# Cross-attention with sixteen heads: the softmax sums folded to 64 partitions on VectorE, and multiplied with ones in four quarters of the TensorE array

## The chip, the cores and the metric

The kernel runs on one core of one Trainium2 chip. The metric is the time of one execution on the device, in microseconds (us). Before the change the median of three runs was 459.59 us (458.1 to 459.76).

## The reference, cut to what matters

```python
qh = (q @ W_qs).reshape(B, Lq, 16, 64)          # B 2, Lq 512, model width 256
kh = (k @ W_ks).reshape(B, 1024, 16, 64)        # k and v are the same context
vh = (v @ W_vs).reshape(B, 1024, 16, 64)
attn = jnp.einsum('bqhd,bkhd->bhqk', qh, kh) / 8
attn = jax.nn.softmax(attn, axis=-1)
out = jnp.einsum('bhqk,bkhd->bqhd', attn, vh).reshape(B, Lq, 1024)
x = out @ fc_w + fc_b + residual
... layer norm over the 256 columns of x
```

Everything is float32. The denominators of the softmax, the sums of the exponentials over the 1024 keys, are what the change works on.

## The kernel before, in words

The work is cut into 16 phases, n = 0 to 15: one phase is one pair of heads of one batch. In a phase the 1024 keys are eight chunks of 128. For each chunk TensorE writes the transposed scores of both heads into two PSUM banks (`scores`, L587), ScalarE takes the exponentials to SBUF (`exps`, L785, tile `probs`), TensorE multiplies them with the values (`times_v`, L602, which writes `heads`), and GpSimd (POOL in the profile) adds the chunk to a running sum in SBUF (`add_chunk`, L393, tile `ksum`, 128 partitions by 2 heads by 512 queries, seven adds in a phase). In the last phase VectorE does these adds (L983).

After the seventh add `ksum` still holds 128 partial sums for each query. In the next phase `denominators(n)` (L611) multiplies it with a tile of ones: one matrix product for each head, 128 partitions by 512 queries, with an output of 64 rows, so that the two heads fill one PSUM bank (`aux`). ScalarE copies the bank to `den` (`keep_denominators`, L770), VectorE turns it and takes reciprocals (`reciprocals`, L955 to L962), and GpSimd multiplies with them.

Ahead of a phase, the largest score of each query is found by sweeps: TensorE computes scores the other way round (`sweep`, L550, into two banks of `aux`), and VectorE reduces them (`pieces`, L903 for both banks at once, L910 for a bank at a time). Two sweeps stand around each pair of score chunks, a "left" one before it and a "right" one behind it, four of each in a phase. `join_max` and `turn_max` (L919, L927) end this, and a DMA spreads the result for the next phase.

Nothing is scheduled by a tool: each engine has a list of instructions in the order written, with waits on semaphores. The three banks of `aux` are handed out by a table (`uses_in_order`): each use names its banks, and TensorE, before it writes one, waits until the use before it has been read (`take`). LEFT is the banks (1, 0), RIGHT the banks (1, 2), SINGLE bank 2.

On TensorE a phase from 1 to 14 reads: left sweep 0, scores of chunks 0 and 1, right sweep 0, projections for phase n + 2, left sweep 1, scores of 2 and 3, right sweep 1, four `times_v` (in phase 1 an extra sweep among them), `denominators(n - 1)`, left sweep 2, scores of 4 and 5, right sweep 2, value and output projections, left sweep 3, and so on. On GpSimd it reads: normalise, a weight split (in some phases), add 1, a weight split, adds 2 and 3, `heads_lo` (L404), `split_wo` (L374, L376), adds 4 to 7. Add 2 waits for the exponentials of chunk 2.

Of the kernel before, what the change touches and what calls it, by code (L numbers as in the profile page):

```python
# [6 lines left out]
ALU = mybir.AluOpType  # L7
ACT = mybir.ActivationFunctionType
# [68 lines left out]
def uses_in_order():  # L77

    order = [(("turn", 0, g), (g % 3,)) for g in range(QT)]
    order += [(("q", 0), (1,)), (("turn", 0, 4), (2,)), (("turn", 0, 5), (0,))]  # L80
    order += [(("k", 0, 0), HEADS), (("k", 0, 1), (2,))]
    order += [(("v", 0, j), (j % 2,)) for j in range(QT)]
    order += [(("q", 1), (2,)), (("max", 0), (0,)), (("k", 1, 0), HEADS)]
    for n in range(PHASES):
        def swept(place, r, banks, n=n):
            return [(("sweep", s), banks) for s in SWEEP_PLAN[n, place, r]]

        order += swept("left", 0, LEFT) + swept("right", 0, RIGHT)
        if n == 0:
            extra = swept("extra", 0, RIGHT)  # L90
            order += [(("k", 1, 1), (0,)), extra[0], (("q", 2), HEADS), (("k", 2, 0), (0,)), extra[1],
                      (("k", 2, 1), HEADS)]
        elif prepares(n):
            order += [(("q", n + 2), (0,))]
            if turned_in(n, 0) is not None:
                order += [(("turn", 1, turned_in(n, 0)), (1,))]
            order += [(("k", n + 2, 0), SINGLE), (("k", n + 2, 1), HEADS)]
        if n == LAST:
            order += [(("den", n - 1), SINGLE)]
        order += swept("left", 1, LEFT) + swept("right", 1, RIGHT) + swept("extra", 1, EXTRA)  # L100
        if 0 < n < LAST:
            order += [(("den", n - 1), SINGLE)]
        order += swept("left", 2, LEFT) + swept("right", 2, RIGHT)
        if values_of(n):
            order += [(("v", values_of(n), 2 * (n % 2)), (0,))]
        if turned_in(n, 1) is not None:
            order += [(("turn", 1, turned_in(n, 1)), (1,))]
        if n >= 2:
            order += [(("out", n - 2, 0), (0,))]
        if values_of(n):  # L110
            order += [(("v", values_of(n), 2 * (n % 2) + 1), (1,) if n >= 2 else SINGLE)]
        if n >= 2:
            order += [(("out", n - 2, 1), SINGLE)]
        if n == LAST - 1:
            order += [(("max", LAST), (1,))]
        order += swept("left", 3, LEFT) + swept("right", 3, RIGHT) + swept("extra", 3, EXTRA)
    return order + [(("den", LAST), SINGLE)] + [(("row", t), ()) for t in range(QT)]
# [19 lines left out]
def build(nc, x, ctx_in, W_qs, W_ks, W_vs, fc_w, fc_b, ln_g, ln_b, out):  # L137
    stack = ExitStack()
    with stack:
        def sb(name, shape, dt=F32):  # L140
            return stack.enter_context(nc.sbuf_tensor(name, shape, dt))
# [21 lines left out]
        v = [sb(f"v{s}", [P, KT, 2 * P]) for s in range(2)]  # L163
        probs = [sb(f"probs{s}", [P, 2, LQ]) for s in range(4)]
        ksum = [sb(f"ksum{s}", [P, 2, LQ]) for s in range(2)]
        piece = [sb(f"piece{s}", [P, 2, 2, QT]) for s in range(2)]
        negmax = sb("negmax", [P, BLOCK], F32R)
        negmax_turned = [sb(f"negmax_turned{s}", [P, BLOCK]) for s in range(2)]
# [28 lines left out]
        def bank(key):  # L197
# [2 lines left out]
                return heads  # L200
            return aux[:, at[0] * 512:(at[0] + 1) * 512]

        def sweep_bank(s, head):

            if s < FIRST:
                return st_bank(s % 2, head)
            at = PLACE["sweep", s][head]
            return aux[:, at * 512:(at + 1) * 512]
# [23 lines left out]
        max_stored, seed_in, seeded = sem("max_stored"), sem("seed_in"), sem("seeded")  # L232
        st_done, exp_done = sem("st_done"), sem("exp_done")
        ksum_done, ksum_last = sem("ksum_done"), sem("ksum_last")
        heads_done, heads_kept, den_kept = sem("heads_done"), sem("heads_kept"), sem("den_kept")
        den_blocks, few_done = sem("den_blocks"), sem("few_done")
        recip_done, norm_done, norm_last = sem("recip_done"), sem("norm_done"), sem("norm_last")
# [107 lines left out]
        def _(eng):  # L345
# [39 lines left out]
            def add_chunk(n, kt):  # L385
                c = KT * n + kt
                eng.wait_ge(exp_done, c + 1)
                if kt == 1 and n >= 2:
                    eng.wait_ge(aux_done, USE["den", n - 2] + 1)
                if kt > 1:  # L390
                    eng.wait_ge(ksum_done, ADDS * n + kt - 1)
                left = probs[(c - 1) % 4] if kt == 1 else ksum[n % 2]
                eng.tensor_tensor(ksum[n % 2][:, :, :], left[:, :, :], probs[c % 4][:, :, :],  # L393
                                  ALU.add).then_inc(ksum_done, 1)
# [84 lines left out]
        def _(eng):  # L479
# [126 lines left out]

            def denominators(n):
                to = take(("den", n))
                eng.wait_ge(*summed(KT * n + KT - 1))
                for head in range(2):  # L610
                    last = nc.tensor.matmul(to[head * DH:(head + 1) * DH, :], ones[:, :], ksum[n % 2][:, head, :],  # L611
                                            start=True, stop=True)
                last.then_inc(aux_done, 1)

            def begin_last_rows(t):
# [117 lines left out]
        def _(eng):  # L733
# [32 lines left out]
            def keep_denominators(n):  # L766
                eng.wait_ge(aux_done, USE["den", n] + 1)
                if n:
                    eng.wait_ge(den_blocks, n)
                nc.scalar.activation(den[:, :], bank(("den", n))[:, :], ACT.Copy).then_inc(den_kept, 1)  # L770

            def heads_hi(n):
                eng.wait_ge(norm_done, n + 1)
# [86 lines left out]
        def _(eng):  # L860
# [76 lines left out]
            def mask_max(n):  # L937
# [5 lines left out]
                rows = bank(("max", n))[:, 0:P].rearrange("p (o c) -> p o c", o=1).broadcast_to([P, QT, P])  # L943
                nc.vector.tensor_tensor(negrow[:, :, :], rows, mask[:, :, :], ALU.mult).then_inc(negrow_done, 1)

            def reciprocals(n):


                if n == LAST:
                    eng.wait_ge(aux_done, USE["den", n] + 1)  # L950
                    src = bank(("den", n))
                else:
                    eng.wait_ge(den_kept, n + 1)
                    src = den
                nc.vector.transpose(den_turned[:, :], src[:, :]).then_inc(den_blocks, 1)  # L955
                eng.wait_ge(den_blocks, n + 1)
                nc.vector.reciprocal(recip_few[:, :], den_turned[:, :].rearrange("p (b j) -> p b j", j=BLOCK)[:, :, 0]) \
                    .then_inc(few_done, 1)
                eng.wait_ge(few_done, n + 1)
                if n:  # L960
                    eng.wait_ge(norm_done, n)
                nc.vector.transpose(recip[:, :].rearrange("p (b j) -> p b j", j=BLOCK),  # L962
                                    recip_few[:, :].rearrange("p (b o) -> p b o", o=1)
                                    .broadcast_to([P, LQ // BLOCK, BLOCK])).then_inc(recip_done, 1)
# [10 lines left out]
            def add_chunk(n, kt):  # L975
                c = KT * n + kt
                eng.wait_ge(exp_done, c + 1)
                if kt == 1:
                    eng.wait_ge(aux_done, USE["den", n - 2] + 1)
                if kt > 1:  # L980
                    eng.wait_ge(ksum_last, kt - 1)
                left = probs[(c - 1) % 4] if kt == 1 else ksum[n % 2]
# [58 lines left out]
            for n in range(PHASES):  # L1041
# [31 lines left out]
                for i in s["left", 1]:  # L1073
                    piece_of_head(i, 1)
                swept(("right", 1))
                adds(2, 2)
                swept(("extra", 1))
                if n + 1 < PHASES and n:
# [62 lines left out]
```

## Time and profile before

| | |
|---|---|
| median of 3 runs | 459.59 us (458.1 to 459.76) |
| the profiled execution | 459.73 us, of which the span of its instructions is 457.9 us |
| mean granted TensorE clock | 0.988 of 2.4 GHz |
| busiest groups | L393 adds on GpSimd 214.8 us, L785 exponentials on ScalarE 124.5 us |
| `times_v` on TensorE (L602) | 118.3 us in 512 matrix instructions |

One execution was profiled. The span runs from its first to its last instruction. PE is TensorE, PEld its loading of weights, DVE is VectorE, ACT is ScalarE, POOL is GpSimd. A float32 matrix product stands in the profile as two MATMUL records. In a timeline neighbouring instructions of one line are merged into one row, with their number behind the x.

### The profile page before, as it was taken

To read this page: it belongs to the slowest core of one execution; us is meant where nothing else is said; L and a number is where in the kernel's file an instruction comes from. 1 tells how busy PE (TensorE), PEld (TensorE's weight loads), DVE (VectorE), ACT (ScalarE), POOL (GpSimd) and SP (SyncE) were. 2 spreads that over 40 slices of the span, in tenths; PEclk is the share of its full clock that TensorE was granted. 3 is DMA by queue.
4 is the path that set the end of the run, shared out by engine and by line. 5 is a ranking of instruction groups with operands and counts; after the bars stand their busy time and mean duration, and the time that the engine had idled before them with its cause. 6 is when DMAs were issued, how large, how long until landed. Compare 5 with 4: busy or idle time off the path is not lost.

```text
span 457.9 us, 7023 instructions
## 1 busy us (share of the span) xinstructions
PE 430.7 (94%) x2542; PEld 267.1 (58%) x2542; DVE 276.3 (60%) x399; ACT 311.5 (68%) x388; POOL 369.6 (81%) x248
## 2 busy tenths in 40 slices
PE   5999999999999999999999999999999999897793
PEld 4675666566565766656565756566465656543353
DVE  2667566565566655565566655575866856542376
ACT  3346686876869677777879776876867687775330
POOL 4608867999889889898889889898979977889544
PEclk9999999999999999999999999999999999989898
DMA  6620203020120203011120203010120101000011
GB/s 226 184 80 16 72 1 106 2 76 7 41 65 3 81 1 106 1 48 35 40 67 4 81 1 105 1 64 20 44 62 1 60 1 59 1 10 2 1 57 48
DMA packets 19374, 21.54 MB, mean 47 GB/s; under 512 B 3340, under 2 KB 16524, under 8 KB 19340
## 3 DMA queue, kind: packets, MB, share of 16 engines
q1 hardware_dynamic: 19052, 20.04, 13.9%
q10 hardware_dynamic: 288, 1.05, 0.8%
q8 instruction: 21, 0.34, 0.3%
q14 instruction: 13, 0.11, 0.1%
HBM read 19.79 MB, written 1.29 MB: 46 GB/s over the span
## 4 chain that ended last, share of the span: by engine, by line
PE 70%; POOL 12%; DVE 6%; ACT 5%; issue 4%; DMA 1%; POOLq 0%; SPq 0%; ACTq 0%; DVEq 0%
PE heads L602 18%; PE st L587 15%; PE aux L530 9%; PE aux L505 8%; POOL ksum L393 8%; PE aux L550 7%; PE aux L646 4%; PE heads L505 4%; PE aux L611 3%; ACT st L795 2%; ACT probs L785 1%; DVE piece L903 1%; DVE y L1010 1%; DMA wqk_raw<-in_L_xattn_W_ks 1%; DVE ksum L983 1%
## 5 line engine op out<-in xcount | busy, mean ns | idle before, releaser
L393 POOL TENSOR_TENSOR ksum<-ksum,probs 128x1024 f32<-128x1024 f32 x90 | 214.8, 2387 | 38.8 <-ACT probs L785 31.8
L785 ACT ACTIVATE probs<-st 128x1024 f32<-128x1024 f32 x128 | 124.5, 1024 | 70.4 <-PE st L587 67.3
L910 DVE TENSOR_REDUCE piece<-aux 128x1 f32<-128x512 f32 x114 | 74.5, 685 | 78.3 <-PE aux L550 78.3
L795 ACT ACTIVATE st<-seed 128x1024 f32<-128x1024 f32 x118 | 118.0, 1033 | 1.2 <-DMA seed<-maxima 1.2
L602 PE MATMUL heads<-probs,v 128*64 128x512 f32 x512 | 118.3, 602 | 0.3
L903 DVE TENSOR_REDUCE piece<-aux 128x2 f32<-128x1024 f32 x63 | 77.1, 1224 | 19.7 <-PE aux L550 19.4
L602 PEld LDWEIGHTS heads<-probs,v 128*64 128x64 f32 x512 | 34.4, 137 | 66.0 <-issue 49.5
L550 PE MATMUL aux<-k_hi,q_hi 64*128 64x512 f32 x240 | 54.4, 445 | 5.7 <-DVE piece L903 2.1
L587 PE MATMUL st<-q_hi,k_hi 64*128 64x512 f32 x256 | 52.7, 402 | 1.6 <-ACT st L795 1.5
L587 PE MATMUL st<-q_hi,k_lo 64*128 64x512 f32 x256 | 51.7, 393 | 0.0
L587 PE MATMUL st<-q_lo,k_hi 64*128 64x512 f32 x256 | 51.4, 392 | 0.0
L550 PEld LDWEIGHTS aux<-k_hi,q_hi 64*128 64x128 f32 x240 | 23.5, 185 | 42.5 <-issue 32.2
L393 POOL TENSOR_TENSOR ksum<-probs 128x1024 f32<-128x1024 f32 x15 | 36.0, 2401 | 4.6 <-ACT probs L785 4.6
L757 ACT ACTIVATE v<-aux 128x512 f32<-128x512 f32 x32 | 19.0, 595 | 17.9 <-PE aux L530 17.9
L587 PEld LDWEIGHTS st<-q_hi,k_hi 64*128 64x128 f32 x256 | 25.1, 187 | 7.7 <-ACT st L795 4.7
L587 PEld LDWEIGHTS st<-q_lo,k_hi 64*128 64x128 f32 x256 | 25.2, 186 | 4.8
L530 PE MATMUL aux<-wv_hi,cT_hi 128*128 128x256 f32 x128 | 28.0, 300 | 0.0
L587 PEld LDWEIGHTS st<-q_hi,k_lo 64*128 64x128 f32 x256 | 25.2, 187 | 4.4
L995 DVE TENSOR_TENSOR y<-aux,y 128x512 f32<-128x512 f32 x28 | 19.2, 690 | 13.0 <-PE aux L646 12.9
L530 PE MATMUL aux<-wv_hi,cT_lo 128*128 128x256 f32 x128 | 25.7, 282 | 0.0
L530 PE MATMUL aux<-wv_lo,cT_hi 128*128 128x256 f32 x128 | 25.6, 282 | 0.0
L404 POOL TENSOR_TENSOR o_lo<-o_norm,o_hi 128x512 fp32r<-128x512 f32 x15 | 20.4, 1357 | 6.4 <-ACT o_hi L774 6.4
(120 smaller groups left out, 634.6 us busy)
## 6 DMA issues: line engine op xcount, KB each, us to landing
seed<-maxima SPq DMA_DIRECT2D x15, 512.0 KB, 3.6
wqk_raw<-in_L_xattn_W_qs SPq DMA_DIRECT2D x16, 128.0 KB, 2.8
wqk_raw<-in_L_xattn_W_ks SPq DMA_DIRECT2D x16, 128.0 KB, 2.7
wv_raw<-in_L_xattn_W_vs SPq DMA_DIRECT2D x8, 256.0 KB, 4.0
wo_raw<-in_L_xattn_fc_w SPq DMA_DIRECT2D x16, 128.0 KB, 2.1
ctx_raw<-in_ctx SPq DMA_DIRECT2D x3, 512.0 KB, 6.9
y<-in_x ACTq DMA_DIRECT2D x1, 512.0 KB, 3.8
ctx_raw<-in_ctx ACTq DMA_DIRECT2D x1, 512.0 KB, 5.9
```

Of the source, the lines that this page charges most:

```text
L393: eng.tensor_tensor(ksum[n % 2][:, :, :], left[:, :, :], probs[c % 4][:, :, :], ALU.add).then_inc(ksum_done, 1)
L404: eng.tensor_tensor(lo[:, :], o_norm[:, :], hi[:, :].bitcast(F32), ALU.subtract).then_inc(o_lo, 1)
L505: last = nc.tensor.matmul(to[:, :], wqk[n % 2][a][:, which, c, :], acts[b][:, c, at:at + 512], start=(i == 0 and c == 0), stop=(i == len(P ...
L530: last = nc.tensor.matmul(to[:, t * 2 * P:(t + 1) * 2 * P], cT[ap][:, c, at:at + P], wv[wp][:, c, :], start=(i == 0 and c == 0), stop=(i = ...
L550: last = nc.tensor.matmul(sweep_bank(s, head), qh[rows, qt * P:(qt + 1) * P], kh[rows, half * 512:(half + 1) * 512], start=True, stop=True)
L587: last = nc.tensor.matmul(st_bank(c % 2, head), left[rows, keys], right[rows, :], start=False, stop=left is kh and right is ql, skip_group ...
L602: last = nc.tensor.matmul(heads[head * DH:(head + 1) * DH, :], v[n // 2 % 2][:, kt, at:at + DH], probs[c % 4][:, head, :], start=(kt == 0) ...
L785: nc.scalar.activation(probs[c % 4][:, :, :], st[c % 2][:, :].rearrange("p (h q) -> p h q", h=2), ACT.Exp).then_inc(exp_done, 1)
L795: nc.scalar.activation(st[c % 2][:, :].rearrange("p (h q) -> p h q", h=2), seed[n % 2][:, :, :], ACT.Copy).then_inc(seeded, 1)
L903: nc.vector.tensor_reduce(piece[n % 2][:, half, :, qt], both.rearrange("p (h k) -> p h k", h=2), AX.X, ALU.max, negate=True).then_inc(piec ...
L910: nc.vector.tensor_reduce(piece[n % 2][:, half, head:head + 1, qt], sweep_bank(s, head), AX.X, ALU.max, negate=True).then_inc(piece_done, 1)
L995: nc.vector.tensor_tensor(tiles, bank(key)[:, :].rearrange("p (t d) -> p t d", d=D), tiles, ALU.add).then_inc(y_done, 1)
```

## The change

The sums of phases 0 to 13 take a new way. VectorE first folds `ksum` from 128 to 64 partitions: for the queries 0 to 255 it adds the upper 64 partitions to the lower ones, for the queries 256 to 511 the lower ones to the upper, two additions of 64 partitions by 512 elements, into a new tile `folded`. Then TensorE makes four products with ones instead of two: each head and each half of the queries in a quarter (64 by 64) of the array, 256 columns each. The two halves go to two PSUM banks, so the denominators are given the banks RIGHT (1 and 2) instead of bank 2 alone. ScalarE copies from both banks. The wait of add 1 on GpSimd for the denominators of two phases ago becomes one for their fold. The sums of phases 14 and 15 go the old way.

```diff
@@ uses_in_order
         if 0 < n < LAST:
-            order += [(("den", n - 1), SINGLE)]
+            order += [(("den", n - 1), RIGHT)]
@@ build
+        folded = sb("folded", [P, 2, LQ // 2])
...
+        def den_bank(n, half):
+            at = PLACE["den", n][half]
+            return aux[:, at * 512:(at + 1) * 512]
@@ add_chunk, on GpSimd, and the one of the last phase on VectorE
                 if kt == 1 and n >= 2:
-                    eng.wait_ge(aux_done, USE["den", n - 2] + 1)
+                    eng.wait_ge(fold_done, 2 * (n - 1))
@@ denominators, on TensorE
-                eng.wait_ge(*summed(KT * n + KT - 1))
-                for head in range(2):
-                    last = nc.tensor.matmul(to[head * DH:(head + 1) * DH, :], ones[:, :], ksum[n % 2][:, head, :],
-                                            start=True, stop=True)
+                if n < LAST - 1:
+                    eng.wait_ge(fold_done, 2 * (n + 1))
+                    for head in range(2):
+                        for half in range(2):
+                            rows = slice(half * DH, (half + 1) * DH)
+                            last = nc.tensor.matmul(den_bank(n, half)[head * DH:(head + 1) * DH, 0:LQ // 2],
+                                                    ones[rows, :], folded[rows, head, :], start=True, stop=True)
+                else:
...
@@ keep_denominators, on ScalarE
-                nc.scalar.activation(den[:, :], bank(("den", n))[:, :], ACT.Copy).then_inc(den_kept, 1)
+                if n < LAST - 1:
+                    at = PLACE["den", n][0]
+                    both = aux[:, at * 512:(at + 2) * 512].rearrange("p (j q) -> p j q", j=2)[:, :, 0:LQ // 2]
+                    nc.scalar.activation(den[:, :].rearrange("p (j q) -> p j q", j=2), both, ACT.Copy).then_inc(den_kept, 1)
...
@@ new, on VectorE
+            def fold_sums(n):
+                eng.wait_ge(*summed(KT * n + KT - 1))
+                if n:
+                    eng.wait_ge(aux_done, USE["den", n - 1] + 1)
+                lower, upper = slice(0, DH), slice(DH, P)
+                first, second = slice(0, LQ // 2), slice(LQ // 2, LQ)
+                nc.vector.tensor_tensor(folded[lower, :, :], ksum[n % 2][lower, :, first], ksum[n % 2][upper, :, first],
+                                        ALU.add).then_inc(fold_done, 1)
+                nc.vector.tensor_tensor(folded[upper, :, :], ksum[n % 2][upper, :, second], ksum[n % 2][lower, :, second],
+                                        ALU.add).then_inc(fold_done, 1)
@@ the list of VectorE, in each phase
                 swept(("right", 1))
+                if 0 < n < LAST:
+                    fold_sums(n - 1)
                 adds(2, 2)
                 swept(("extra", 1))
                 if n + 1 < PHASES and n:
                     join_max(n + 1)
```

On VectorE, in one of the middle phases, the place behind right sweep 1 reads so before the change (`piece` is what a reduced sweep leaves, `negmax` the joined maxima):

```order
L885 TENSOR_TENSOR k_lo<-heads,k_hi 128x512 [waits qk_hi]
L910 TENSOR_REDUCE piece<-aux 128x1 [waits sweep_done]
L903 TENSOR_REDUCE piece<-aux 128x2 [waits sweep_done]
L919 TENSOR_REDUCE negmax<-piece 128x8 [waits neg_turned,piece_done]
L927 STREAM_TRANSPOSE negmax_turned<-negmax 128x32 [waits max_stored,neg_done]
L910 TENSOR_REDUCE piece<-aux 128x1 [waits sweep_done] x2
```

and so in the changed kernel, whose lines are numbered on by 20 here (L923 is what L903 was):

```order
L905 TENSOR_TENSOR k_lo<-heads,k_hi 128x512 [waits qk_hi]
L930 TENSOR_REDUCE piece<-aux 128x1 [waits sweep_done]
L923 TENSOR_REDUCE piece<-aux 128x2 [waits sweep_done]
L974 TENSOR_TENSOR folded<-ksum 64x512 [waits aux_done,ksum_done]
L976 TENSOR_TENSOR folded<-ksum 64x512
L939 TENSOR_REDUCE negmax<-piece 128x8 [waits neg_turned,piece_done]
L947 STREAM_TRANSPOSE negmax_turned<-negmax 128x32 [waits max_stored,neg_done]
L930 TENSOR_REDUCE piece<-aux 128x1 [waits sweep_done] x2
```

The two folds stand ahead of the joining of the maxima; nothing else has moved there. On TensorE, from the last `times_v` of the four over the denominators to the scores of chunk 4, it reads before:

```order
L602 MATMUL heads<-probs,v 64x512 [waits exp_done]
L602 MATMUL heads<-probs,v 64x512
L611 MATMUL aux<-ksum,ones 64x512 [waits ksum_done,piece_done]
L611 MATMUL aux<-ksum,ones 64x512
L550 MATMUL aux<-k_hi,q_hi 128x512 [waits piece_done,qk_hi]
L550 MATMUL aux<-k_hi,q_hi 128x512
L587 MATMUL st<-q_hi,k_hi 128x512 [waits seeded]
```

and now, with lines numbered on by 7 to 10:

```order
L609 MATMUL heads<-probs,v 64x512 [waits exp_done]
L609 MATMUL heads<-probs,v 64x512
L621 MATMUL aux<-folded,ones 64x256 [waits fold_done,piece_done]
L621 MATMUL aux<-folded,ones 64x256 x3
L557 MATMUL aux<-k_hi,q_hi 128x512 [waits piece_done,den_kept,qk_hi]
L557 MATMUL aux<-k_hi,q_hi 128x512
L594 MATMUL st<-q_hi,k_hi 128x512 [waits seeded]
```

The order is the same; left sweep 2 right behind the denominators now waits for `den_kept`, ScalarE's copy of them, since it writes bank 1. Before, the first sweep with that wait was right sweep 2, behind the scores of chunks 4 and 5.

## Rows read from the trace of the kernel before

**Rows 1.** The page's section 1: busy us (share of the span) x instructions.
```profile
PE 430.7 (94%) x2542; PEld 267.1 (58%) x2542; DVE 276.3 (60%) x399; ACT 311.5 (68%) x388; POOL 369.6 (81%) x248
```

**Rows 2.** Windows: stretch, length, busy us (count) of PE, PEld, DVE, ACT, POOL, clock.
```profile
265.57:291.10 25.53, 25.45 (x156) 15.96 (x154) 15.25 (x22) 19.64 (x24) 22.05 (x14) 1.00 0.15 48
```

**Rows 3.** Waits: who waited for whom, us in total, times, longest.
```profile
ACT den L770 <- PE aux L611: 16.5, 15, 2.1
...
PE aux L611 <- POOL ksum L393: 5.4, 1, 5.4
```

**Rows 4.** Timeline of phase 9: start, us, engine, line, out<-in, xcount, [idle before].
```profile
273.94 2.38 POOL L393 TENSOR_TENSOR ksum<-ksum,probs 128x1024 f32<-128x1024 f32 x1 [1.29 <-ACT probs L785]
...
275.12 0.17 DVE L919 TENSOR_REDUCE negmax<-piece 128x8 fp32r<-128x16 f32 x1
...
276.45 2.36 POOL L393 TENSOR_TENSOR ksum<-ksum,probs 128x1024 f32<-128x1024 f32 x1
...
276.64 0.60 PE L602 MATMUL heads<-probs,v 128*64 128x512 f32 x2
277.07 1.03 PE L611 MATMUL aux<-ksum,ones 128*64 128x512 f32 x4
...
278.02 0.50 PE L550 MATMUL aux<-k_hi,q_hi 64*128 64x512 f32 x2
...
278.14 0.60 ACT L770 ACTIVATE den<-aux 128x512 f32<-128x512 f32 x1 [0.96 <-PE aux L611]
```

**Rows 5.** Timeline, POOL and DVE together, end of phase 14.
```profile
420.44 2.35 POOL L393 TENSOR_TENSOR ksum<-ksum,probs 128x1024 f32<-128x1024 f32 x1
...
422.01 1.86 DVE L983 TENSOR_TENSOR ksum<-probs 128x1024 f32<-128x1024 f32 x1 [8.10 <-ACT probs L785]
...
422.93 3.13 POOL L393 TENSOR_TENSOR ksum<-ksum,probs 128x1024 f32<-128x1024 f32 x1
```

**Rows 6.** Timeline, phase 12: POOL and DVE, and the denominators on PE.
```profile
354.24 2.36 POOL L393 TENSOR_TENSOR ksum<-ksum,probs 128x1024 f32<-128x1024 f32 x1
...
354.97 1.79 DVE L1010 TENSOR_SCALAR y<-y,meanvar,rstd 128x256 f32<-128x256 f32 x1
...
356.42 1.06 PE L611 MATMUL aux<-ksum,ones 128*64 128x512 f32 x4
...
356.68 2.60 DVE L1010 TENSOR_SCALAR y<-y,meanvar,rstd 128x256 f32<-128x256 f32 x1
...
356.75 2.38 POOL L393 TENSOR_TENSOR ksum<-ksum,probs 128x1024 f32<-128x1024 f32 x1
```

**Rows 7.** Timeline, add 2 and denominators in phase 8.
```profile
248.57 2.37 POOL L393 TENSOR_TENSOR ksum<-ksum,probs 128x1024 f32<-128x1024 f32 x1
...
251.53 1.03 PE L611 MATMUL aux<-ksum,ones 128*64 128x512 f32 x4
```

**Rows 8.** Timeline, phase 1: add 2, the extra sweep's reduction, denominators.
```profile
67.17 2.37 POOL L393 TENSOR_TENSOR ksum<-ksum,probs 128x1024 f32<-128x1024 f32 x1 [1.59 <-ACT probs L785]
...
69.30 1.23 DVE L903 TENSOR_REDUCE piece<-aux 128x2 f32<-128x1024 f32 x1 [0.96 <-PE aux L550]
...
70.88 1.03 PE L611 MATMUL aux<-ksum,ones 128*64 128x512 f32 x4
```

**Rows 9.** Timeline, add 2 and denominators in phase 14.
```profile
403.41 2.36 POOL L393 TENSOR_TENSOR ksum<-ksum,probs 128x1024 f32<-128x1024 f32 x1 [1.18 <-ACT probs L785]
...
408.37 1.02 PE L611 MATMUL aux<-ksum,ones 128*64 128x512 f32 x4
```

**Rows 10.** Windows around the two falls of PE's granted clock (columns as in rows 2).
```profile
398.26:402.26 4.00, 1.90 (x14) 0.78 (x10) 2.70 (x4) 3.87 (x5) 3.55 (x2) 1.00 0.00 0
402.26:405.67 3.41, 3.41 (x12) 1.58 (x14) 1.31 (x2) 2.80 (x3) 2.26 (x1) 0.50 0.00 0
...
420.90:426.15 5.25, 0.00 (x0) 0.00 (x0) 1.86 (x1) 1.07 (x2) 5.11 (x3) 1.00 0.00 0
426.15:429.56 3.41, 3.35 (x11) 1.49 (x12) 0.71 (x1) 1.19 (x2) 1.14 (x1) 0.50 0.02 5
```

More of the change, by code:

```diff
@@ L234, in build @@
         ksum_done, ksum_last = sem("ksum_done"), sem("ksum_last")
+        fold_done = sem("fold_done")
         heads_done, heads_kept, den_kept = sem("heads_done"), sem("heads_kept"), sem("den_kept")
@@ L608, in denominators @@
                 to = take(("den", n))
-                eng.wait_ge(*summed(KT * n + KT - 1))
-                for head in range(2):
-                    last = nc.tensor.matmul(to[head * DH:(head + 1) * DH, :], ones[:, :], ksum[n % 2][:, head, :],
-                                            start=True, stop=True)
+                if n < LAST - 1:
[7 more added lines that the diff above has]
+                    eng.wait_ge(*summed(KT * n + KT - 1))
+                    for head in range(2):
+                        last = nc.tensor.matmul(to[head * DH:(head + 1) * DH, :], ones[:, :], ksum[n % 2][:, head, :],
+                                                start=True, stop=True)
                 last.then_inc(aux_done, 1)
@@ L769, in keep_denominators @@
                     eng.wait_ge(den_blocks, n)
-                nc.scalar.activation(den[:, :], bank(("den", n))[:, :], ACT.Copy).then_inc(den_kept, 1)
+                if n < LAST - 1:
+                    at = PLACE["den", n][0]
+                    both = aux[:, at * 512:(at + 2) * 512].rearrange("p (j q) -> p j q", j=2)[:, :, 0:LQ // 2]
+                    nc.scalar.activation(den[:, :].rearrange("p (j q) -> p j q", j=2), both, ACT.Copy).then_inc(den_kept, 1)
+                else:
+                    nc.scalar.activation(den[:, :], bank(("den", n))[:, :], ACT.Copy).then_inc(den_kept, 1)
             def heads_hi(n):
@@ L944, in mask_max @@
                 nc.vector.tensor_tensor(negrow[:, :, :], rows, mask[:, :, :], ALU.mult).then_inc(negrow_done, 1)
+            def fold_sums(n):
+                eng.wait_ge(*summed(KT * n + KT - 1))
+                if n:
[6 more added lines that the diff above has]
+                                        ALU.add).then_inc(fold_done, 1)
             def reciprocals(n):
@@ L978, in add_chunk @@
                 if kt == 1:
-                    eng.wait_ge(aux_done, USE["den", n - 2] + 1)
+                    eng.wait_ge(fold_done, 2 * (n - 1))
                 if kt > 1:
```

## The prediction, written before the changed kernel was run

> **What bounds the kernel now.** I read the page's busy shares first: TensorE is busy 94% of the span, GpSimd 81%, VectorE 60% [rows 1]. A window one phase long shows it sharper: of 25.53 us PE is busy 25.45, POOL 22.05, DVE 15.25 [rows 2]. So in the middle phases TensorE sets the pace, and whatever leaves it idle there lengthens the run by as much. The waits say the same: ScalarE's copy of the denominators is always early and waits for PE, 16.5 us over 15 times, while PE waits for the sums from GpSimd only once, 5.4 us, for those of phase 14 [rows 3]. Then I read the timeline of phase 9, since the change works at one place of each phase [rows 4]. There add 3 follows add 2 on POOL 0.13 us behind its end (276.32 to 276.45), DVE joins the maxima at 275.12, PE begins the denominators at 277.07 and, without a pause, left sweep 2 at 278.02; ScalarE's copy of the denominators runs beside that sweep, from 278.14 for 0.60 us.
>
> **What it removes.** The four matrix records of the denominators run as two pairs, the two heads side by side. The last pair of `times_v`, of the same shape, began at 276.64 and the first pair of the denominators at 277.07, so a pair of 512 columns takes 0.43 us, two take 0.86, and from the first record to the sweep it is 0.95 us [rows 4]. With 256 columns and four quarters at work together the streaming is 0.43 us in all: 0.43 saved, 14 times, 6.0 us. If the quarters run only two at a time, nothing is saved. I take the full saving (heads already run side by side in pairs) and keep zero as the other end.
>
> **What it adds on PE.** Left sweep 2 now waits for ScalarE's copy. Before, 0.95 us from the first record to the sweep. Now: the group of records is 1.03 - 0.43 = 0.60 us long; 0.04 us later (278.10 to 278.14) the copy starts, 0.60 us; the way back to PE I take as another 0.05. That is 1.29 us, 0.34 more than before, the saving already counted; without the saving it is 0.77. PE has nothing else in its list to do: behind the sweep are queued the scores of chunks 4 and 5, so all of it is lost. ScalarE is free then, it waited 0.96 us for the denominators before [rows 4].
>
> **What it adds on DVE, and the term that decides.** The folds read two tiles from SBUF. Before, the middle phases have no such instruction on DVE; the one place where one meets a GpSimd addition is the start of the last phase [rows 5]. POOL's add ran from 420.44 to 422.79. DVE's add was issued at 422.01 and ended at 423.87, 1.08 us after POOL's end. I take these 1.08 us for what 1024 elements need alone. POOL's next add, issued at 422.93, took 3.13 instead of 2.37 us and ended 2.19 us behind DVE's. So they do not share: each stood still until the other had finished. A second place shows what a pair does [rows 6]. In phase 12 DVE issues two scalings (L1010) beside adds 2 and 3: the first ends at 356.76, just behind the end of add 2 (356.60), the second at 359.28, just behind the end of add 3 (359.13). Between the two, POOL's waiting add went first. That is the very place where the folds will stand, ahead of the joining at 275.12 in phase 9 and so in the middle of add 2.
>
> The Trainium skill, in "SBUF — State Buffer", section "Who interferes with whom", says that a VectorE instruction with two inputs from SBUF contends with a GpSimd one that reads SBUF, and that the first to start holds the port for the whole instruction; rows 5 and 6 agree. It adds that the order of issue decides who is blocked, and by that rule the second fold, issued after POOL's add 3, is behind it, which is what rows 6 show.
>
> Phase 9, step by step [rows 4, 5]: add 2 ends at 276.32. Fold one needs 0.54 us (half of 1.08, half the elements) and ends at 276.86. Add 3, waiting since 276.45, ends 2.19 us later, at 279.05. Fold two ends at 279.59. With 0.14 us for the signal (as between POOL's own two adds) PE starts the denominators at 279.73, not 277.07: 2.66 us. With the copy, 3.00 us. In general the start is the end of add 2 plus 3.41.
>
> - Phases 3, 5, 7, 9, 11, 13 and, by the same distance, 2 and 4: 8 x 3.00 = 24.0.
> - Phases 6, 8, 10: add 2 ends at 250.94 and the denominators stood at 251.53 in phase 8 [rows 7]: 2.82 + 0.34 = 3.16, three times 9.5.
> - Phase 12: add 2 ends at 356.60, denominators at 356.42 [rows 6]: 3.59 + 0.34 = 3.9.
> - Phase 1: add 2 ends at 69.54, fold two at 72.81; here the extra sweep's reduction (1.23 us) stands behind the folds, and the denominators need the bank that it frees, so 72.81 + 1.23 + 0.14 = 74.18 against 70.88 [rows 8]: 3.3 + 0.34 = 3.6.
> - Phase 14: 405.77 + 3.41 = 409.18 against 408.37 [rows 9], 0.8 + 0.34; but there POOL's chain of adds leads to the wait of 5.4 us [rows 3], and it is held up by the two folds, 1.08. I take 1.1.
>
> Sum 42.1 us. POOL itself loses 2 x 0.54 us a phase, 15 us in all, but it gets 3 us of room in each, so I cost that at nothing. The DMA that spreads the maxima is issued some 4 us later on DVE's account; its result is wanted only for the seeds of the next phase, which move with PE. The wait of add 1 is earlier met than before, nothing.
>
> **The clock.** PE's granted clock fell twice: from 402.26 it was 0.5 (1.2 GHz) for 3.41 us after PE had been idle 2.1 of 4.00 us, and from 426.15 for 3.41 us after 5.25 us idle [rows 10]. Now PE stands still 2.66 us, works half a microsecond, and stands again for about 0.86: 3.5 of 4.0 us in each phase, more than ahead of the first fall. So I expect a fall in nearly all. In 3.41 us at 1.2 GHz a busy PE loses 1.7 us; where the stretch begins inside the stall it loses less, down to about none. I take 1.1 for 13 phases (phase 14 is led by POOL): 14.3 us.
>
> 459.7 (profiled execution; its span is 457.9 and the median 459.59, so no correction) + 42.1 + 14.3 = 516 us.
>
> **The rivals.**
> - A, as above, but the clock stays at 2.4 GHz: 459.7 + 42.1 = 502. For it: the half microsecond of work splits the stall. Against: rows 10.
> - B, both folds slip in between add 2 and add 3. In phase 9 fold two ends at 277.40, PE starts at 277.54: 0.47 + 0.34 = 0.81 for 12 phases, 1.4 in phase 1 and 0.3 in phase 14: 459.7 + 11.5 = 471. For it: DVE's second is ready when its first ends. Against: rows 6.
> - C, the folds are not held up at all. Issued at 275.12, done by 276.5, PE does not wait for them; the copy stays: 14 x 0.34 = 4.8, or 14 x 0.77 = 10.8 if the quarters do not run together: 465 to 471. Against: rows 5, the same operation with two SBUF inputs. The Trainium skill, "TensorEngine Tiling (Array Packing)", section "Key Properties", says that a change of the tiling mode drains the array; the change puts one more ahead of each group. Rows 4 leave 0.95 - 0.86 = 0.1 us for such a step, and only in C would it count, 1.4 us on top; in the others PE is idle there anyway.
> - D, faster: the folds are free and the copy hides too, since left sweep 2 finds its bank read when it comes. Then 14 x 0.43 = 6.0 us are gained, 454. It decides at whether the copy ends within 0.95 - 0.43 = 0.52 us of the first record; against it, the copy alone takes 0.60 [rows 4].
> - E, the change is not exact in size: the clock stays down for two stretches in a phase, or DVE's delay reaches its sweeps and holds PE again: 13 x 1 us more, 529.
>
> **How the numbers follow.** Forecast 516, chance 0.58 (its own range 508 to 524); A 0.17; B 0.09; C 0.07; E 0.06; D and anything near no change 0.03. A measurement of this kernel can tell about 0.5% (2.3 us) from no change. Faster 0.015, same 0.015, slower 0.97. The range, 478 to 532, holds the forecast, A, E, and what lies between B and A; it leaves out B, C and D, 0.19.
>
> **What would show it.** In the timeline of phase 9: the first fold ending half a microsecond behind add 2, add 3 lasting about 2.8 us from its issue, the second fold ending half a microsecond behind add 3; the waits with PE's denominators waiting for DVE's `folded`, about 2.7 us each, 14 times, and left sweep 2 waiting for ScalarE's `den`, 0.8 us; matrix records of 256 columns in two sets of four some 0.21 us apart; a granted clock under 1.00 in most phases. The forecast is wrong if the second fold does not wait for add 3, if PE finds `folded` ready, or if the clock holds (then A).

## The result: 12.7% slower, and the profile after

The changed kernel took 517.66 us (median of 4 runs, 516.23 to 524.47) against 459.67 us for the kernel before in the same comparison; the ratio is 1.127 with a 95% interval of 1.124 to 1.130. The execution of 524.47 us ran in a slower state, with a lower clock, and is left out of the ratio. The profiled execution took 518.60 us, of which the span is 516.8.

The page of the changed kernel: its busy shares, TensorE's granted clock in 40 slices of the span, and the chain that ended last, by engine and by line:

```profile
PE 446.8 (86%) x2598; PEld 282.0 (55%) x2598; DVE 333.9 (65%) x427; ACT 312.8 (61%) x388; POOL 379.8 (73%) x248
...
PEclk9999988979899998989989899999989899989797
...
PE 62%; DVE 14%; issue 11%; POOL 7%; ACT 4%; DMA 1%; POOLq 0%; SPq 0%; DVEq 0%; ACTq 0%
PE st L594 14%; PE heads L609 11%; PE aux L537 9%; PE aux L512 8%; PE aux L557 7%; DVE folded L976 7%; POOL ksum L400 5%; PE aux L661 4%; PE heads L512 4%; DVE piece L930 2%; PE aux L621 2%; DVE piece L923 2%; DVE k_lo L905 2%; ACT st L815 1%; DMA wqk_raw<-in_L_xattn_W_ks 1%
```

The clock line of the kernel before, for comparison:

```profile
PEclk9999999999999999999999999999999999989898
```

TensorE fell from 94% to 86% of a longer span [rows 1], and its clock line now dips all along the span. VectorE gained 57.6 us of busy time with 28 new instructions, 2.06 us each, where a fold that nothing holds up takes 0.69 us (the last experiment): most of that "busy" time is an instruction that has been issued and stands still. The chain now passes through the second fold (L976).

The waits of the changed kernel, who waited for whom, in total, times, longest:

```profile
ACT den L788 <- PE aux L621: 50.1, 14, 5.3
...
PE aux L621 <- DVE folded L976: 32.1, 13, 3.4
...
PE aux L557 <- issue: 9.8, 13, 0.8
...
PE aux L626 <- POOL ksum L400: 5.6, 1, 5.6
```

The second row is new: 13 times TensorE waited for the second fold, 2.5 us each; in phase 1 it waited for the reduction behind the folds. The third is left sweep 2 in 13 phases, put down to "issue"; the timeline shows that it is the wait for the copy. The last is the old wait for the sums of phase 14 [rows 3].

Phase 9 of the changed kernel in its timeline, the place of rows 4:

```profile
311.65 2.36 POOL L400 TENSOR_TENSOR ksum<-ksum,probs 128x1024 f32<-128x1024 f32 x1 [1.29 <-ACT probs L805]
...
312.84 1.73 DVE L974 TENSOR_TENSOR folded<-ksum 64x512 f32<-64x512 f32 x1
...
313.93 1.03 PE L609 MATMUL heads<-probs,v 128*64 128x512 f32 x4
...
314.16 2.61 POOL L400 TENSOR_TENSOR ksum<-ksum,probs 128x1024 f32<-128x1024 f32 x1
...
314.60 2.72 DVE L976 TENSOR_TENSOR folded<-ksum 64x512 f32<-64x512 f32 x1
...
316.74 1.72 POOL L411 TENSOR_TENSOR o_lo<-o_norm,o_hi 128x512 fp32r<-128x512 f32 x1
...
317.47 0.66 PE L621 MATMUL aux<-folded,ones 64*64 64x256 f32 x8 [2.52 <-DVE folded L976]
...
318.19 0.60 ACT L788 ACTIVATE den<-aux 128x512 f32<-128x512 f32 x1 [3.29 <-PE aux L621]
...
318.89 0.50 PE L557 MATMUL aux<-k_hi,q_hi 64*128 64x512 f32 x2 [0.75 <-issue]
```

Read it as a relay. Add 2 ends at 314.01, fold one at 314.57. Add 3, issued at 314.16, ends at 316.77. Fold two, issued at 314.60, ends at 317.32. The denominators start at 317.47; the last pair of `times_v` began at 314.36 (second half of the L609 row), so TensorE, without the wait, would have gone on at 314.79: 2.68 us lost. Then the sweep comes 1.42 us behind the first record instead of 0.95.

The last view is windows from the end of the exponentials of chunk 2 in phase 2 to the same point in phase 13, eleven phases; columns: stretch, length, busy us (count) of PE, PEld, DVE, ACT and POOL, PE's granted clock, DMA share, GB/s. The kernel before:

```profile
93.22:379.86 286.64, 283.49 (x1708) 177.21 (x1706) 178.90 (x258) 216.72 (x269) 254.88 (x160) 1.00 0.13 41
```

The changed kernel, the same eleven phases, and two stretches at the lower clock in it:

```profile
99.67:434.43 334.76, 296.31 (x1752) 189.49 (x1750) 223.68 (x280) 217.76 (x269) 262.54 (x160) 0.94 0.11 35
...
409.03:415.86 6.83, 6.09 (x30) 4.24 (x31) 3.89 (x7) 2.65 (x3) 3.81 (x4) 0.50 0.30 98
...
197.40:200.80 3.40, 2.84 (x14) 2.47 (x16) 1.29 (x2) 1.13 (x2) 1.19 (x3) 0.50 0.28 92
```

So 48.1 of the 58.9 us of span are in these eleven phases; 6.5 came before them (phase 1) and 4.3 after.

### The profile page after: what moved, and what is told of

Its sections match the earlier page's. It is cut to its first block, busy times and chain, and to the rows that moved or that the text cites. A ratio compares the mean times of both kernels' runs of the same rounds, so it can differ in the third digit from the quotient of the medians.

```text
span 516.8 us, 7176 instructions
## 1 busy us (share of the span) xinstructions
PE 446.8 (86%) x2598; PEld 282.0 (55%) x2598; DVE 333.9 (65%) x427; ACT 312.8 (61%) x388; POOL 379.8 (73%) x248
## 4 chain that ended last, share of the span: by engine, by line
PE 62%; DVE 14%; issue 11%; POOL 7%; ACT 4%; DMA 1%; POOLq 0%; SPq 0%; DVEq 0%; ACTq 0%
PE st L594 14%; PE heads L609 11%; PE aux L537 9%; PE aux L512 8%; PE aux L557 7%; DVE folded L976 7%; POOL ksum L400 5%; PE aux L661 4%; PE heads L512 4%; DVE piece L930 2%; PE aux L621 2%; DVE piece L923 2%; DVE k_lo L905 2%; ACT st L815 1%; DMA wqk_raw<-in_L_xattn_W_ks 1%
## 5 line engine op out<-in xcount | busy, mean ns | idle before, releaser
L609 PE MATMUL heads<-probs,v 128*64 128x512 f32 x512 | 118.9, 604 | 0.2
L923 DVE TENSOR_REDUCE piece<-aux 128x2 f32<-128x1024 f32 x63 | 77.1, 1223 | 30.9 <-PE aux L557 30.9
L609 PEld LDWEIGHTS heads<-probs,v 128*64 128x64 f32 x512 | 34.4, 138 | 66.8 <-issue 50.5
L557 PE MATMUL aux<-k_hi,q_hi 64*128 64x512 f32 x240 | 58.5, 473 | 14.0 <-issue 9.8
L594 PE MATMUL st<-q_hi,k_hi 64*128 64x512 f32 x256 | 57.6, 432 | 1.3 <-ACT st L815 1.2
L594 PE MATMUL st<-q_lo,k_hi 64*128 64x512 f32 x256 | 57.3, 430 | 0.0
L594 PE MATMUL st<-q_hi,k_lo 64*128 64x512 f32 x256 | 57.1, 428 | 0.0
L621 PE MATMUL aux<-folded,ones 64*64 64x256 f32 x112 | 10.4, 440 | 35.3 <-DVE folded L976 32.1
L788 ACT ACTIVATE den<-aux 128x512 f32<-128x512 f32 x14 | 8.4, 598 | 50.1 <-PE aux L621 50.1
L976 DVE TENSOR_TENSOR folded<-ksum 64x512 f32<-64x512 f32 x14 | 38.1, 2722 | 0.4
L411 POOL TENSOR_TENSOR o_lo<-o_norm,o_hi 128x512 fp32r<-128x512 f32 x15 | 26.3, 1750 | 8.1 <-ACT o_hi L794 8.1
L594 PEld LDWEIGHTS st<-q_lo,k_hi 64*128 64x128 f32 x256 | 28.9, 208 | 4.8
L594 PEld LDWEIGHTS st<-q_hi,k_lo 64*128 64x128 f32 x256 | 28.5, 206 | 4.5
```

Of the source, the lines that this page charges most:

```text
L411: eng.tensor_tensor(lo[:, :], o_norm[:, :], hi[:, :].bitcast(F32), ALU.subtract).then_inc(o_lo, 1)
L557: last = nc.tensor.matmul(sweep_bank(s, head), qh[rows, qt * P:(qt + 1) * P], kh[rows, half * 512:(half + 1) * 512], start=True, stop=True)
L594: last = nc.tensor.matmul(st_bank(c % 2, head), left[rows, keys], right[rows, :], start=False, stop=left is kh and right is ql, skip_group ...
L609: last = nc.tensor.matmul(heads[head * DH:(head + 1) * DH, :], v[n // 2 % 2][:, kt, at:at + DH], probs[c % 4][:, head, :], start=(kt == 0) ...
L923: nc.vector.tensor_reduce(piece[n % 2][:, half, :, qt], both.rearrange("p (h k) -> p h k", h=2), AX.X, ALU.max, negate=True).then_inc(piec ...
L976: nc.vector.tensor_tensor(folded[upper, :, :], ksum[n % 2][upper, :, second], ksum[n % 2][lower, :, second], ALU.add).then_inc(fold_done, 1)
```

## The experiments

The theory: a VectorE addition with both inputs in SBUF and a GpSimd addition take turns, each whole; two folds in a row therefore wait for two GpSimd adds, TensorE waits for the second fold, then for the copy, and its clock falls. Rivals: VectorE simply has no time there; crossing the halves of the partitions is what is slow; the copy or the clock costs nothing or nearly all. Where no interval is given below, the kernel was run once.

### One line: only the bank

```diff
         if 0 < n < LAST:
-            order += [(("den", n - 1), SINGLE)]
+            order += [(("den", n - 1), RIGHT)]
```

> The kernel before with one line changed: the denominators of phases 0 to 13 take the banks RIGHT instead of bank 2, so that they stand in bank 1. No fold, no quarters. It prices the wait of left sweep 2 for ScalarE's copy by itself. Theory (PE is the bound and has nothing else in its list): first record to sweep 0.96 us becomes 1.03 + 0.05 + 0.60 + 0.10 = 1.78 us in phases 1 to 13, 13 x 0.82 = 10.7 us, 470 us; granted clock as before. Rival (the wait is hidden by slack elsewhere, and the fold alone made the kernel slower): 460 us.

Measured: 467.09 us against 459.42, ratio 1.016 (1.014 to 1.019). Its timeline in phase 9:

```profile
282.76 1.03 PE L611 MATMUL aux<-ksum,ones 128*64 128x512 f32 x4
284.53 0.50 PE L550 MATMUL aux<-k_hi,q_hi 64*128 64x512 f32 x2 [0.74 <-issue]
```

From the first record to the sweep it is 1.77 us, 0.82 more than in rows 4, as expected, in 13 phases. The time is 3 us under the 470 expected. In the profiled execution (468.53 us) the eleven phases of the window above (here from 93.95 to 387.15) grew by 6.6 us, from 286.64 to 293.20, and not by 11 x 0.82 = 9.0, since in a few of them TensorE had waited a little further on anyway; in phases 11 and 12 of the kernel before, 1.6 us of it was a wait for VectorE:

```profile
PE aux L550 <- DVE piece L910: 1.6, 2, 0.9
```

The wait for the copy is real, and slack hides only a part of it. The clock of these eleven phases was 1.00: stalls of 0.74 us did not lower it.

### Folds with one input

Both folds are replaced in this way, the second with `upper` and `second`:

```diff
-nc.vector.tensor_tensor(folded[lower, :, :], ksum[n % 2][lower, :, first], ksum[n % 2][upper, :, first],
-                        ALU.add).then_inc(fold_done, 1)
+nc.vector.tensor_reduce(folded[lower, :, :], ksum[n % 2][lower, :, first].rearrange("p h (q o) -> p h q o", o=1),
+                        AX.X, ALU.max).then_inc(fold_done, 1)
```

> The changed kernel with each fold replaced by a VectorE reduction over an axis of length one, of the same 64 x 512 elements, that reads one SBUF tile instead of two; the other half of the partial sums is left out of the denominators. Theory (the folds wait because they need the SBUF port that GpSimd's adds hold): no wait for the folds, PE idle ahead of the denominators 0 us in nearly all phases, clock near that of before, only the copy's 0.46 us in 13 phases is left: 459.7 + 6 = 466 us. Rival (VectorE has no time for two more instructions there, or the wait for the semaphore itself costs): 500 us or more, with PE waiting for `folded`.

Measured: 464.80 us, clock 0.99. The timeline in phase 9:

```profile
278.63 0.67 DVE L974 TENSOR_REDUCE folded<-ksum 64x512 f32<-64x512 f32 x1
279.33 0.68 DVE L976 TENSOR_REDUCE folded<-ksum 64x512 f32<-64x512 f32 x1
...
280.80 0.66 PE L621 MATMUL aux<-folded,ones 64*64 64x256 f32 x8
282.22 0.50 PE L557 MATMUL aux<-k_hi,q_hi 64*128 64x512 f32 x2 [0.76 <-issue]
```

Same place, same size, same waits, and the two take 0.67 and 0.68 us while GpSimd's add runs beside them. 53 of the 58 us are gone. VectorE's time and the semaphore are not the cause. The run changes two things at once, the number of inputs and the operation; a place in the kernel before tells them apart. There VectorE's L885 is a TENSOR_TENSOR too, with one input in PSUM and one in SBUF, and it stands in the middle of a GpSimd add:

```profile
295.33 2.39 POOL L393 TENSOR_TENSOR ksum<-probs 128x1024 f32<-128x1024 f32 x1
...
296.42 0.69 DVE L885 TENSOR_TENSOR k_lo<-aux,k_hi 128x512 fp32r<-128x512 f32 x1 [0.83 <-ACT k_hi L751]
```

It was not held up; all 32 of these instructions took 0.68 to 0.69 us. So it is the second input from SBUF, not the operation, that makes the folds wait. This does not free every instruction with one large input: the scaling L1010 has only one and was held up for a whole add [rows 6].

### Only the second fold with one input

Of the two replacements above only the second is made.

> The changed kernel with only the second fold replaced by the one-input reduction (half the partial sums of the queries 256 to 511 left out). Theory (each two-input fold waits for the add that is running, and a waiting add goes ahead of the second fold): fold one ends 0.55 us behind add 2, the second op 0.6 us later, PE idle 0.5 us a phase instead of 2.68, clock near full: 459.7 + 12 x (0.5 + 0.46) + 1 = 472 us. Rival (one held-up fold is enough to lose the place, the second costs little): above 490 us.

Measured: 476.08 us. In phase 9 the first fold waits as before, and what follows it does not:

```profile
284.24 1.73 DVE L974 TENSOR_TENSOR folded<-ksum 64x512 f32<-64x512 f32 x1
286.00 0.68 DVE L976 TENSOR_REDUCE folded<-ksum 64x512 f32<-64x512 f32 x1
...
286.83 0.66 PE L621 MATMUL aux<-folded,ones 64*64 64x256 f32 x8 [0.48 <-DVE folded L976]
```

TensorE loses 0.64 us here instead of 2.68. The time is 4 us above the 472 expected: add 2 is late in phase 12, TensorE lost 1.55 us there, and the clock fell once behind it. One held-up fold is cheap, the second is dear, since a whole add of 2.4 us goes ahead of it.

### Two inputs, but no crossing

```diff
-nc.vector.tensor_tensor(folded[lower, :, :], ksum[n % 2][lower, :, first], ksum[n % 2][upper, :, first],
+nc.vector.tensor_tensor(folded[lower, :, :], ksum[n % 2][lower, :, first], ksum[n % 2][lower, :, second],
...
-nc.vector.tensor_tensor(folded[upper, :, :], ksum[n % 2][upper, :, second], ksum[n % 2][lower, :, second],
+nc.vector.tensor_tensor(folded[upper, :, :], ksum[n % 2][upper, :, second], ksum[n % 2][upper, :, first],
```

> The changed kernel with two-input folds that stay in their own partitions (lower half with lower half, upper with upper), so the sums mix two queries and are not the softmax's; operands, sizes and waits are otherwise the same. Theory (the port, taken by any instruction with two SBUF inputs): as the changed kernel, 517 us, PE idle 2.7 us a phase. Rival (the crossing between the partition halves makes the folds slow): 466 us.

Measured: 517.27 us, clock 0.942, both as in the changed kernel. The second fold lasts as long as there (2720 ns in the middle there too):

```profile
L976 DVE TENSOR_TENSOR folded<-ksum x14: 2720/2722/2742, 68.5 to 462.7; 64x512 f32<-64x512 f32 x14
```

The crossing is not the cause. The Trainium skill, "SBUF — State Buffer", section "Who interferes with whom", says that a VectorE instruction with two SBUF inputs contends with a GpSimd one that reads SBUF. This run and the one-input run agree with it: 2.72 against 0.68 us.

### TensorE kept busy while it waits

```diff
                 if n < LAST - 1:
+                    for _ in range(3):
+                        for head in range(2):
+                            nc.tensor.matmul(den_bank(n, 0)[head * DH:(head + 1) * DH, :], ones[:, :],
+                                             mask[:, :, :].rearrange("p q o -> p (q o)"), start=True, stop=True)
                     eng.wait_ge(fold_done, 2 * (n + 1))
```

> The changed kernel, with PE made to work while it waits for the folds: three extra pairs of float32 products of ones with a constant tile of 512 columns, 2.6 us in all, ahead of the wait, into the bank that the denominators then overwrite. The stall stays the same length, only PE's idleness goes. Theory (the clock falls because PE is idle 3.6 of 4 us, and the falls cost some 15 us): no falls in phases 1 to 13, denominators at the same distance behind the last times_v, 502 us. Rival (the falls cost nothing, since the rest of the phase has slack, and the whole 58 us is stall): 517 us. Second rival (the extra products delay the denominators): over 510 us with a clock of 1.00.

Measured: 504.65 us, clock 0.982. The eleven phases of the window above:

```profile
101.41:420.80 319.39, 308.88 (x1884) 188.56 (x1882) 223.86 (x280) 216.79 (x269) 262.95 (x160) 1.00 0.12 36
```

They take 319.4 us at a clock of 1.00, against 334.8 at 0.94, and 286.6 before. On TensorE phase 9 reads, with the extra products as L619 and the denominators as L625:

```profile
305.47 1.46 PE L609 MATMUL heads<-probs,v 128*64 128x512 f32 x6
306.75 2.74 PE L619 MATMUL aux<-mask,ones 128*64 128x512 f32 x12
309.43 0.66 PE L625 MATMUL aux<-folded,ones 64*64 64x256 f32 x8
```

The denominators begin 3.10 us behind the last pair of `times_v`, in the changed kernel 3.12, so the stall is the same and the difference is the clock: 15.4 us. The rest, 32.8 us, is the stall and the copy. Phase 1 is not as meant: there the extra products had to wait for a bank, ran at 1.2 GHz, and set the denominators 4.2 us later than in the changed kernel. That is more than the 2.7 us by which the whole run came out over the 502 expected.

### The folds in two places

On VectorE fold one is moved ahead of the second reduction of left sweep 1, fold two stays:

```diff
+                if 0 < n < LAST:
+                    fold_sums(n - 1, 0)
                 for i in s["left", 1]:
                     piece_of_head(i, 1)
                 swept(("right", 1))
                 if 0 < n < LAST:
-                    fold_sums(n - 1)
+                    fold_sums(n - 1, 1)
```

> The changed kernel with fold one moved on VectorE ahead of the second reduction of left sweep 1, behind the lows of k; fold two stays behind right sweep 1. The results are the reference's. Theory (each fold is held by at most the GpSimd instruction that runs, so two folds in two places wait for one add and not for two in a row): in odd phases fold one finds GpSimd idle and PE idle ahead of the denominators is 0.1 us; in even phases fold one waits 0.8 us, add 2 is pushed back, fold two ends 0.5 us late; with the copy's 0.46 us, 459.7 + 6 + 3 = 469 us, no fall of the clock. Rival (moving one fold does not help, since the second still meets add 3): above 490 us.

Measured: 470.01 us. The even phase 8, where both folds find GpSimd at work:

```profile
251.67 1.31 DVE L973 TENSOR_TENSOR folded<-ksum 64x512 f32<-64x512 f32 x1
...
254.74 1.02 DVE L976 TENSOR_TENSOR folded<-ksum 64x512 f32<-64x512 f32 x1
...
255.91 0.66 PE L621 MATMUL aux<-folded,ones 64*64 64x256 f32 x8 [0.40 <-DVE folded L976]
```

and the odd phase 9 on TensorE:

```profile
280.19 1.89 PE L609 MATMUL heads<-probs,v 128*64 128x512 f32 x8
...
282.01 0.66 PE L621 MATMUL aux<-folded,ones 64*64 64x256 f32 x8
```

Behind the last pair of `times_v` the denominators now begin 0.56 us late in phase 8 and 0.1 us late in phase 9, where it was 2.85 and 2.68. The 0.1 us is no wait: it is the step to another tile shape, and stands also where nothing is waited for. It is not the folds but their standing in a row beside two adds in a row that costs 47 us.

### The work placed anew, with one-input folds

The folds stand ahead of the lows of q in even phases and behind the second lows of k in odd ones; further

```diff
                 times_v(first + 2)
+                if den_of is not None:
+                    denominators(den_of)
                 times_v(first + 3)
...
-                if n >= 2:
-                    heads_hi(n - 2)
                 if 0 < n < LAST:
                     keep_denominators(n - 1)
+                if n >= 2:
+                    heads_hi(n - 2)
```

> Folds replaced by one-input reductions (half the partial sums left out) and the work placed anew: folds ahead of the lows of q in even phases and behind the second lows of k in odd ones, denominators between the third and the fourth times_v of the phase, ScalarE's copy ahead of the highs of the heads. It asks what the quarters are worth when neither the folds nor the copy are waited for. Theory (0.43 us saved per group, 0.1 to 0.2 us of it given back at the two changes of shape): 459.5 - 14 x 0.25 = 456 us. Rival (a group of quarters in the middle costs as much as the old one): 460 us.

Measured: 462.06 us, where 456 was expected and 460 by the rival. Phase 8, where TensorE waits for nothing:

```profile
250.49 1.03 PE L609 MATMUL heads<-probs,v 128*64 128x512 f32 x4
251.44 0.66 PE L621 MATMUL aux<-folded,ones 64*64 64x256 f32 x8
252.04 1.08 PE L609 MATMUL heads<-probs,v 128*64 128x512 f32 x4
253.05 0.50 PE L557 MATMUL aux<-k_hi,q_hi 64*128 64x512 f32 x2
```

The four pairs of `times_v` from 250.49 take 4 x 0.43 = 1.72 us, the step to the sweep 0.09 (0.95 - 0.86, rows 4); of the 2.56 us to 253.05 that leaves 0.75 for the group of quarters, against 0.86 for the old group. Between two groups of `times_v` the quarters gain 0.11 us, not 0.43. In the odd phases even that was lost: the folds delay the reduction of right sweep 1, and TensorE waited for its bank (PE's L621 waited for DVE's L923 seven times, 2.1 us in all). The eleven phases took 286.88 us (93.65 to 380.53), before 286.64; the other 2.1 us of span were lost outside them, among them 1.4 us more of waiting for the sums of phase 14 (6.8 against 5.4), and the clock then stayed low for 10.2 us where it had been 3.4.

This placement has one more change of shape than the changed kernel, since `times_v` comes back behind the quarters. What they are worth in the changed kernel's own place shows in phase 14 of the first one-input run. There the scores follow the denominators and nothing is waited for:

```profile
411.68 0.60 PE L609 MATMUL heads<-probs,v 128*64 128x512 f32 x2
412.21 0.66 PE L621 MATMUL aux<-folded,ones 64*64 64x256 f32 x8
412.81 0.50 PE L594 MATMUL st<-q_hi,k_hi 64*128 64x512 f32 x2
```

In the kernel before, the same scores begin here, with the denominators at 408.37 [rows 9]:

```profile
409.33 0.51 PE L587 MATMUL st<-q_hi,k_hi 64*128 64x512 f32 x2
```

From the first record to the scores it is 0.60 instead of 0.96 us, 0.36 less; the group itself starts 0.53 us behind the last pair of `times_v` instead of 0.43, 0.10 more. So the quarters gain 0.26 us there.

### The same placement with the real folds

> The same placement with the real folds; the results are the reference's. Theory (the folds stand where GpSimd is between two instructions or has only a short one left, so VectorE loses less than its slack): between 456 and 461 us, no difference that counts from the kernel before. Rival (the folds still hold VectorE up, now ahead of the lows of q and k, on which PE waits): 465 to 480 us, with PE waiting for VectorE at the sweeps or the projections.

Measured: 485.68 us (481.82 to 490.25) against 459.73, ratio 1.050 (1.047 to 1.054). That is above the rival's 465 to 480 too. Phase 9, where GpSimd had been idle until add 2:

```profile
289.25 0.69 DVE L974 TENSOR_TENSOR folded<-ksum 64x512 f32<-64x512 f32 x1
289.97 2.76 DVE L976 TENSOR_TENSOR folded<-ksum 64x512 f32<-64x512 f32 x1
```

and on GpSimd:

```profile
289.80 2.39 POOL L400 TENSOR_TENSOR ksum<-ksum,probs 128x1024 f32<-128x1024 f32 x1 [1.29 <-ACT probs L805]
```

Fold one finds the way free and takes 0.69 us. Add 2 is issued at 289.80, while fold one runs, fold two at 289.97; add 2 goes first and fold two takes 2.76 us. Between fold one's issue and add 2's lie 0.55 us, and this holds one of the folds, not two. In the odd phases the reduction of right sweep 1 then came late, and TensorE waited for it 15.3 us in seven phases, so for VectorE, as the rival had it. The clock, which the rival did not count, fell in five of the first 13 phases.

## Why the prediction was right, and where its steps were off

The forecast was 516 us and the time 517.66. Its main mechanism is shown, some of its terms are not of the size given.

- **The two turns.** Forecast for phase 9: add 2's end plus 3.41 us, TensorE idle 2.66 us. Measured 314.01 + 3.46 and 2.68. The even phases 6, 8, 10: forecast 2.82, measured 2.84 to 2.86. Phase 12: 3.59 and 3.60. Phase 1: 3.30 and 3.33. Phase 14: 0.81 and 0.85. One row pair of the last phase [rows 5] and one of phase 12 [rows 6] were enough for this; the one-input and the no-crossing run, with L885 of the kernel before, show the cause. The list of signs said that add 3 would last about 2.8 us from its issue; its own steps give 2.60 (276.45 to 279.05), and 2.61 was measured.
- **The quarters** were the step that failed in size. The prediction took the whole 0.43 us saving; the group of records did shrink (1.03 to 0.66 us, so the four quarters do work together), but it starts 0.10 us later behind `times_v`, and what follows gains 0.36 and not 0.43: 0.26 us are left, and 0.11 where `times_v` follows. In phases 1 to 13 of the changed kernel the later start lies inside the stall, and the rest inside the copy term.
- **The copy** was forecast at 0.34 us and is 0.47 (1.42 against 0.95): the group is 0.66 and not 0.60 us long, the copy starts 0.06 us behind it and not 0.04, and from the copy's end to the sweep it is 0.10, not 0.05.
- **The sum without the clock** was forecast as 34.4 us for phases 2 to 12 and is 32.8. By the idle times it would be 36; some 3 us were given back. Of these, 1.6 us are waits that TensorE had in phases 11 and 12 of the kernel before, behind the scalings on VectorE, and that are gone from the changed one. The prediction had no such term.
- **The clock** was forecast as a fall in nearly all of 13 phases at 1.1 us each, 14.3. It fell in ten; phases 4, 9 and 13 had none. In three (1, 2 and 12) the stretch at 1.2 GHz lasted 6.8 us, not 3.4. So the falls were fewer and some were longer than forecast, and in phases 2 to 12 the two errors cancel by luck: 7 x 3.41 + 2 x 6.83 = 37.5 us at the lower clock, where the forecast has 11 x 3.41, the same. What was too low is the cost: 15.4 us over these eleven phases, 1.4 each, against 1.1 each, 12.1. Why 4, 9 and 13 escaped, with the same 2.68 us of idleness, no run settles.
- **The total.** Phases 2 to 12 were forecast at 34.4 + 12.1 = 46.5 us and took 48.1 more than before. One term was too high and one too low, so part of the nearness of 516 to 517.66 is luck.
- **GpSimd** had room, as forecast, for what it lost in the middle phases (L411 took 1.72 instead of 1.3 us). In phase 14 its delay counts: from the start of add 2 to the end of the seventh add it took 23.4 us, before 22.7, so 0.7 us and not the 1.1 of the forecast.

Of the rivals, A (no fall of the clock) is what the busy-wait run looks like, at 504.65; B and C did not happen, but the runs with one held-up fold and with one-input folds landed near them, at 476 and 465. D did not happen: it needed the copy to end within 0.52 us of the first record, and the copy began 0.72 us behind it (317.47 to 318.19). And with nothing waited for, the quarters were worth 0.26 us and not D's 0.43.

No version here beats the kernel before. The nearest with all the sums is the one-line change without folds (467.1). An estimate from the 0.26 us of phase 14 puts what the quarters could bring, if neither folds nor copy were waited for, at 14 x 0.26 = 3.6 us, 0.8% of the time; no run here reaches it.

## What to carry to other kernels

- Before a two-input VectorE instruction is put beside long GpSimd instructions, look in the timeline for what GpSimd has running and waiting at that moment: the new instruction lasts until the running one ends, and each further one in a row lets one more go ahead. Spread such instructions, or use one that these runs show undisturbed: the one-input reduction, or a TENSOR_TENSOR with its other input in PSUM (L885). One large input alone is no guarantee, as L1010 shows.
- Count the buffer, not only the work: an output that now needs a bank which the very next instruction writes puts a copy of 0.60 us, and 0.8 us in all, on the path of an engine that was never idle.
- A long idle stretch of TensorE can cost more than its length: here stalls of 2.7 us and then 0.75 in each phase, 32.8 us in eleven phases, brought 15.4 us of lower clock. The stalls of 0.74 us in the one-line run brought none in the same phases.

## What the runs showed of the hardware that I had not expected

- Four float32 products of 64 x 64 with 256 columns do run together, two sets of four records in 0.66 us, where two products of 128 x 64 with 512 columns need 1.03; but of the 0.43 us that this would save, 0.26 are left behind `times_v` and ahead of the scores, and 0.11 between two groups of `times_v`.
- The granted clock may stay at 1.2 GHz for 6.8 us, where most of the stretches here lasted 3.4, though TensorE was busy 6.09 of these 6.83 us in phase 12.
- A one-input reduction over an axis of length one copies 64 x 512 elements in 0.67 us beside a running GpSimd add, undisturbed. A TENSOR_TENSOR with one of its inputs in PSUM is undisturbed too, 0.69 us.
